# A quarter of the key norm moved from VectorE to ScalarE, with every engine's calls in a written order

**Profiler page.** The page is one execution under the profiler, slowest core; times in us unless marked ns, Lnnn a source line. Parts: engine busy times, 40 slices in busy tenths (PEclk is TensorE's granted clock), DMA queues, the critical chain, the costliest instruction groups (busy, mean ns, idle before and its releaser), DMA issues.

```text
span 299.3 us, 7760 instructions
## 1 busy us (share of the span) xinstructions
PE 274.2 (92%) x2185; PEld 246.0 (82%) x2185; DVE 269.9 (90%) x710; ACT 249.3 (83%) x1101; POOL 214.4 (72%) x355
## 2 busy tenths in 40 slices
PE   6889887989999899999998999999989999999994
PEld 5778776879888788889897889888879888789894
DVE  3668989989999999999999999999999899987893
ACT  3689968979999988999998999988988987973760
POOL 3565866757787868788778678888888666773562
PEclk9999979999999999999999999999999999999999
DMA  6998499986756475656569746656747957430012
GB/s 186 312 238 238 115 162 235 250 125 98 123 103 111 88 125 106 107 108 108 108 111 171 121 95 117 114 107 109 127 85 116 185 108 141 75 70 2 0 38 105
DMA packets 116075, 37.74 MB, mean 126 GB/s; under 512 B 106304, under 2 KB 115520, under 8 KB 116032
## 3 DMA queue, kind: packets, MB, share of 16 engines
q1 hardware_dynamic: 115744, 37.24, 62.8%
q10 hardware_dynamic: 288, 0.00, 0.0%
HBM read 9.96 MB, written 1.05 MB: 37 GB/s over the span
## 4 chain that ended last, share of the span: by engine, by line
POOL 23%; PE 22%; DVE 15%; issue 14%; ACT 13%; DMA 10%; SPq 2%; POOLq 1%; ACTq 0%; DVEq 0%
POOL rr L617 10%; ACT Q L796 5%; POOL Pq L554 4%; ACT sqj L785 4%; DVE Q L1473 3%; DMA Wvr<-in_L_xattn_Wv 3%; ACT Pr L814 3%; PE bS L1223 3%; DVE nb L1485 2%; DVE Pq L1499 2%; DMA T<-Pq 2%; POOL sse L612 2%; POOL rs L562 2%; POOL Wqr L554 2%; DMA TQ<-Q 2%
## 5 line engine op out<-in xcount | busy, mean ns | idle before, releaser
L814 ACT ACTIVATE Pr<-bS,nb 128x256 f32<-128x256 f32 x128 | 61.9, 513 | 3.8 <-DVE Pq L1499 2.8
L617 POOL TENSOR_TENSOR rr<-sse,mhalf 128x8 f32<-128x8 f32 x32 | 55.0, 1718 | 3.2 <-DVE Q L1473 0.7
L554 POOL TENSOR_SCALAR Pq<-Pr,rs 128x256 f16<-128x256 f32 x80 | 39.6, 495 | 14.6 <-DMA T<-Pq 7.3
L1485 DVE TENSOR_REDUCE nb<-bS 128x2 f32<-128x512 f32 x64 | 43.3, 676 | 1.4 <-PE bS L1041 1.4
L1039 PE MATMUL bO<-T,ch 128*128 128x256 f16 x128 | 35.2, 275 | 8.3 <-DVE Ol L1449 7.3
L1039 PE MATMUL bY<-WWh,Oh 128*128 128x256 f32 x128 | 39.3, 307 | 0.3 <-DVE Ol L1449 0.2
L1039 PE MATMUL bS<-kh,TQ 128*128 128x256 f16 x128 | 35.4, 277 | 2.2 <-DVE kl L1480 1.7
L1499 DVE SCALAR_TENSOR_TENSOR Pq<-Pr,rs,Pq 128x256 f16<-128x256 f32 x80 | 36.8, 501 | 0.1
L776 ACT ACTIVATE sqj<-bB 128x128 bf16<-128x128 f32 x128 | 35.2, 334 | 1.1 <-PE bB L1041 1.0
L1040 PE MATMUL bY<-WWl,Oh 128*128 128x256 f32 x128 | 35.7, 279 | 0.0
L1041 PE MATMUL bY<-WWh,Ol 128*128 128x256 f32 x128 | 35.7, 279 | 0.0
(11 more groups left out here) (221 smaller groups left out, 1042.3 us busy)
## 6 DMA issues: line engine op xcount, KB each, us to landing
Wqr<-in_L_xattn_Wq SPq DMA_DIRECT2D x8, 256.0 KB, 3.7
Wor<-in_L_xattn_Wo SPq DMA_DIRECT2D x2, 1024.0 KB, 8.7
Wkr<-in_L_xattn_Wk SPq DMA_DIRECT2D x8, 128.0 KB, 3.8
Wvr<-in_L_xattn_Wv SPq DMA_DIRECT2D x2, 512.0 KB, 7.6
WvT<-in_L_ffn_W_fc SPq DMA_DIRECT2D x1, 1024.0 KB, 6.4
Wor<-in_L_ffn_W_proj SPq DMA_DIRECT2D x1, 1024.0 KB, 5.5
out<-xn SPq DMA_DIRECT2D x4, 256.0 KB, 2.1
xt<-in_x SPq DMA_DIRECT2D x1, 768.0 KB, 8.4
```

What stands on the lines that cost most here:

```text
L554: last = gp.tensor_scalar(planes(n, u, 0)[:, t], tiles_p(u)[:, t], rs[u][:, t:t + 1], UNIT, ALU.mult, ALU.mult)
L617: gp.tensor_tensor(rr[:, :], sse[:, :], mhalf[:, 0:2 * UT], ALU.pow).then_inc(r_done, 1)
L814: last = act.activation(Pr[u][:, t, :], bS[u][:, t * SKV:(t + 1) * SKV], ACT.Exp, bias=nb[u][:, t:t + 1], scale=1.0, accum_out=su[u][:, t: ...
L1485: dve.tensor_reduce(nb[u][:, :], bS[u][:, :].rearrange("p (t k) -> p t k", t=QT), AX.X, ALU.max, negate=True).then_inc(nb_done[u], 1)
```

**Old kernel.**

| what | value |
| --- | --- |
| time, median of 3 | 299.86 us |
| time of the profiled execution | 301.07 us |
| its span | 299.3 us |
| TensorE matmuls busy | 274.2 us, 92% of the span |
| VectorE busy | 269.9 us, 90% |
| ScalarE busy | 249.3 us, 83% |
| GpSimd busy | 214.4 us, 72% |
| granted TensorE clock, mean | 0.994 of full speed |
| chain of waits, by engine | GpSimd 23%, TensorE 22%, VectorE 15%, issue 14%, ScalarE 13%, DMA 10% |

**Reference program.**

```python
# attention on layernorm(x)
q = (hidden_states @ Wq).reshape(B, Sq, H, D)
k = (encoder_hidden_states @ Wk).reshape(B, Skv, H, D)
v = (encoder_hidden_states @ Wv).reshape(B, Skv, H, D)
q = rmsnorm(q, gq)
k = rmsnorm(k, gk)
scores = jnp.einsum('bqhd,bkhd->bhqk', q, k) * scale
attn = jax.nn.softmax(scores, axis=-1)
out = jnp.einsum('bhqk,bkhd->bqhd', attn, v)
out = out.reshape(B, Sq, H * D)
x = x + out @ Wo
# feed-forward on layernorm(x), its weights reduced to three values a group of 64
w1 = _ternary_weight(W_fc, GROUP)
h = jnp.einsum('bsd,hd->bsh', x, w1)
h = jnp.square(jax.nn.relu(h))
hn = _rms_norm(h)
w2 = _ternary_weight(W_proj, GROUP)
x = x + jnp.einsum('bsh,dh->bsd', hn, w2)
```

**Modification.** ScalarE gets a call `k_norm`, which writes the first of the four 128-column tiles of `kn` (`KA = 1`), and VectorE's `k_norm` writes the other three and waits for ScalarE's. One wait is added in `t_scale`. The loops over the middle steps are replaced on all five queues by one line for each call, in an order that differs from step to step, and the calls before and after the loops are reordered too. The diff, with one stretch of the order of each compute engine's list and the loop that it replaces:

```diff
@@
     UT = 2 * KT
+    KA = 1
     NG = 2 * KC * HID // GROUP
...
         kn_done = sem("kn_done")
+        kna_done = sem("kna_done")
         kt_done = sem("kt_done")
...
@@ sync
-            for i in range(HEAD, STEPS - 1):
-                if i == 17:
-                    turn_w(0)
-                if i + 2 < STEPS:
-                    turn_q(i + 2)
-                turn_p(i, 0)
-                turn_p(i, 1)
-                if i == 26:
-                    turn_w(1)
...
+            turn_q(12)
+            turn_p(9, 1)
+            turn_p(10, 0)
+            turn_q(13)
+            turn_p(10, 1)
...
@@ gpsimd
-            for i in range(HEAD, TAIL):
-                if i in W1_AT:
-                    w1_home(W1_AT.index(i))
-                split_p_hi(i, 0)
-                rescale(i, 0)
-                split_p_hi(i, 1)
-                rescale(i, 1)
-                if i in CTX_AT:
-                    ctx_low(CTX_AT[i])
-                norms(i + 3)
...
+            rescale(9, 0)
+            split_p_hi(9, 0)
+            norms(12)
+            rescale(9, 1)
+            split_p_hi(9, 1)
...
@@ scalar
+
+            def k_norm(n):
+                act.wait_ge(r_done, n + 1)
+                if n >= 1:
+                    act.wait_ge(kt_done, n)
+                for j in range(KA):
+                    last = act.activation(kn[:, j, :], bB[:, j * D:(j + 1) * D], ACT.Copy, scale=rr[:, UT + j:UT + j + 1])
+                last.then_inc(kna_done, 1)
...
-            for i in range(HEAD, TAIL):
-                if i in CTX_AT:
-                    ctx_copy(CTX_AT[i])
-                square_q(i + 3)
-                o_hi(i - 1, 0)
-                if i + 3 in T_AT:
-                    ternary(T_AT[i + 3])
-                if i in T_AT:
-                    ternary_sign(T_AT[i])
-                square_k(i + 3)
-                k_hi(i + 2)
-                o_hi(i - 1, 1)
-                exps(i + 1, 0)
-                q_hi(i + 3)
-                exps(i + 1, 1)
-                if i + 1 in X_AT:
-                    x_hi(X_AT[i + 1])
...
+            exps(9, 0)
+            k_norm(11)
+            q_hi(11)
+            square_q(12)
+            square_k(12)
+            o_hi(7, 1)
+            exps(9, 1)
+            ternary_sign(2)
+            k_hi(11)
+            exps(10, 0)
+            q_hi(12)
+            o_hi(8, 0)
+            k_norm(12)
+            exps(10, 1)
...
@@ tensor
-            for i in range(HEAD, TAIL):
-                scores(i + 1, 0)
-                attend(i - 1, 0)
-                keys(i + 3)
-                turn_k(i + 2)
-                scores(i + 1, 1)
-                attend(i - 1, 1)
-                project(i - 1, 0)
-                queries(i + 4)
-                project(i - 1, 1)
-                if i + 1 in X_AT:
-                    turn_x(X_AT[i + 1])
...
+            queries(12)
+            keys(12)
+            turn_k(11)
+            attend(7, 1)
+            scores(10, 0)
+            queries(13)
+            scores(10, 1)
+            attend(8, 0)
+            project(7, 0)
+            project(7, 1)
...
@@ vector
             def k_norm(n):
-                dve.wait_ge(r_done, n + 1)
-                if n >= 1:
-                    dve.wait_ge(kt_done, n)
-                dve.tensor_tensor(kn[:, :, :], bB[:, :].rearrange("p (t d) -> p t d", t=UT),
-                                  rr[:, UT:2 * UT].unsqueeze(2).broadcast_to([P, UT, D]), ALU.mult).then_inc(kn_done, 1)
+                dve.wait_ge(kna_done, n + 1)
+                dve.tensor_tensor(kn[:, KA:UT, :], bB[:, KA * D:UT * D].rearrange("p (t d) -> p t d", t=UT - KA),
+                                  rr[:, UT + KA:2 * UT].unsqueeze(2).broadcast_to([P, UT - KA, D]), ALU.mult).then_inc(kn_done, 1)
...
                 dve.wait_ge(t_wb, c + 1)
+                if c >= 1:
+                    dve.wait_ge(t_scr, c)
                 dve.tensor_reduce(gsum[:, :], w2x, AX.X, ALU.add).then_inc(t_sum, 1)
...
-            for i in range(HEAD, TAIL):
-                k_norm(i + 2)
-                q_lo(i + 2)
-                recip(i, 1)
...
-                o_lo(i - 1, 0)
-                split_p_lo(i, 0)
-                maxes(i + 1, 1)
-                split_p_lo(i, 1)
-                o_lo(i - 1, 1)
-                if i - 1 in T_AT:
-                    t_compare(T_AT[i - 1])
-                k_lo(i + 2)
-                recip(i + 1, 0)
...
+            k_norm(11)
+            o_lo(7, 0)
+            maxes(9, 1)
+            q_lo(11)
+            split_p_lo(8, 1)
+            o_lo(7, 1)
+            split_p_lo(9, 0)
+            maxes(10, 0)
+            recip(9, 1)
+            k_lo(11)
+            maxes(10, 1)
...
```

More of the change, by code:

```diff
@@ L507, in _ @@
+            turn_q(28)
+            turn_p(26, 0)
+            turn_q(29)
+            turn_p(26, 1)
+            turn_p(27, 0)
+            turn_p(27, 1)
+            turn_q(30)
+            turn_p(28, 0)
+            turn_w(1)
+            turn_p(28, 1)
+            turn_q(31)
+            turn_p(29, 0)
+            turn_p(29, 1)
+            turn_p(30, 0)
+            turn_p(30, 1)
             turn_p(31, 0)
@@ new lines, in _ @@
+            rescale(4, 0)
+            split_p_hi(4, 0)
+            norms(7)
+            rescale(4, 1)
+            split_p_hi(4, 1)
+            ln_rstd(3, 2)
+            rescale(5, 0)
+            split_p_hi(5, 0)
+            norms(8)
+            split_p_hi(5, 1)
+            rescale(5, 1)
+            rescale(6, 0)
+            split_p_hi(6, 0)
+            norms(9)
+            rescale(6, 1)
+            split_p_hi(6, 1)
+            rescale(7, 0)
+            ctx_low(2)
+            split_p_hi(7, 0)
@@ new lines, in _ @@
+            norms(13)
+            split_p_hi(11, 0)
+            ternary(1)
+            rescale(11, 0)
+            ln_rstd(4, 3)
+            norms(14)
+            ternary(2)
+            rescale(11, 1)
+            split_p_hi(11, 1)
+            split_p_hi(12, 0)
+            rescale(12, 0)
+            norms(15)
+            rescale(12, 1)
+            split_p_hi(12, 1)
+            split_p_hi(13, 0)
+            ternary(3)
+            norms(16)
+            rescale(13, 0)
+            split_p_hi(13, 1)
@@ new lines, in _ @@
+            rescale(13, 1)
+            ternary(4)
+            rescale(14, 0)
+            split_p_hi(14, 0)
+            norms(17)
+            split_p_hi(14, 1)
+            rescale(14, 1)
+            rescale(15, 0)
+            split_p_hi(15, 0)
+            ternary(5)
+            norms(18)
+            rescale(15, 1)
+            split_p_hi(15, 1)
+            ln_rstd(5, 0)
+            ternary(6)
+            split_p_hi(16, 0)
+            rescale(16, 0)
+            norms(19)
+            split_p_hi(16, 1)
@@ new lines, in _ @@
+            rescale(16, 1)
+            split_p_hi(17, 0)
+            rescale(17, 0)
+            ternary(7)
+            norms(20)
+            rescale(17, 1)
+            split_p_hi(17, 1)
+            rescale(18, 0)
+            split_p_hi(18, 0)
+            split_p_hi(18, 1)
+            rescale(18, 1)
+            norms(21)
+            ternary(8)
+            rescale(19, 0)
+            split_p_hi(19, 0)
+            split_p_hi(19, 1)
+            rescale(19, 1)
+            norms(22)
+            ternary(9)
@@ new lines, in _ @@
+            split_p_hi(20, 0)
+            rescale(20, 0)
+            norms(23)
+            rescale(20, 1)
+            split_p_hi(20, 1)
+            split_p_hi(21, 0)
+            ln_rstd(6, 1)
+            rescale(21, 0)
+            norms(24)
+            ternary(10)
+            split_p_hi(21, 1)
+            rescale(21, 1)
+            rescale(22, 0)
+            split_p_hi(22, 0)
+            norms(25)
+            ternary(11)
+            ctx_low(3)
+            split_p_hi(22, 1)
+            rescale(22, 1)
@@ new lines, in _ @@
+            rescale(23, 0)
+            split_p_hi(23, 0)
+            norms(26)
+            rescale(23, 1)
+            split_p_hi(23, 1)
+            rescale(24, 0)
+            split_p_hi(24, 0)
+            ternary(12)
+            rescale(24, 1)
+            split_p_hi(24, 1)
+            norms(27)
+            ternary(13)
+            rescale(25, 0)
+            split_p_hi(25, 0)
+            w1_home(0)
+            w1_home(1)
+            split_p_hi(25, 1)
+            rescale(25, 1)
+            norms(28)
@@ L973, in _ @@
-            o_hi(26, 0)
+            exps(5, 0)
+            k_norm(7)
+            o_hi(3, 0)
+            q_hi(7)
+            square_q(8)
+            ternary_sign(0)
+            square_k(8)
+            exps(5, 1)
+            o_hi(3, 1)
+            k_hi(7)
+            square_q(9)
+            k_norm(8)
+            exps(6, 0)
+            o_hi(4, 0)
+            q_hi(8)
+            square_k(9)
+            ternary_sign(1)
+            o_hi(4, 1)
+            exps(6, 1)
+            ctx_copy(2)
@@ new lines, in _ @@
+            k_hi(8)
+            o_hi(5, 0)
```

(229 more changed lines are left out.)

1089 lines of the change are left out of this document (821 added, 268 removed).

**Estimate beforehand.** VectorE's queue and its order were taken to bound 40 to 240 us. About 2 us from less VectorE work and 0.5 from the order gave 299.9 - 2.5 = 297.4 us, between 293 and 302.

**Outcome.** The edit cost 1.4% of the run time.

| | time, median (range, runs) | ratio to before (95% interval) |
| --- | --- | --- |
| before | 299.53 us (299.12 to 300.55, 4) | |
| after | 304.09 us (302.92 to 304.45, 4) | 1.014 (1.010 to 1.018) |

The kernel became slower by 1.4%, some 4.4 us. The prediction was 297.4 us, between 293 and 302.

What follows compares the result with a forecast made beforehand.

Steps and rivals of the forecast that it cites:

- the cycle of the norms: Per step: rr 1.73, key norm 0.67, four squares of 0.28, 3.5 us with some key matmuls beside, where a step takes 7.3.
- VectorE's queue bounds the kernel between 40 and 240 us: VectorE, busy 190.7 of 200 us, and its queue's order bound that stretch; 128 columns fewer remove 4.2 us over 32 steps.
- perhaps 2: Of 3.5 us less VectorE work in the full stretch, perhaps 2 us arrive at the end.
- ScalarE becomes as full as the others, and the cycle of the norms has room: 40 to 240 us: one more activation a step adds 7.8 us, ScalarE reaches 188.5 of 200; the norms' cycle has room.
- The new order gives 0.5 us: Larger unknown: it can shorten TensorE's 7.3 us and VectorE's 3.2 us of waits or add some; taken as 0.5 us gained.
- The first 40 and last 60 us stay unchanged: Start and end of the kernel, outside the full stretch: no change in time assumed.
- The rival with 303 us: ScalarE's queue: new activation delays exponentials and output copies 0.1 us in each of 32 steps, VectorE returning nothing; slower: chance 0.24.

**Why the prediction was wrong.**

**Main cause.** The written order is itself 1.5% slower than the loops of before (ratio 1.015, 1.008 to 1.021, with the key norm wholly on VectorE), and moving a quarter of the key norm from VectorE to ScalarE gave nothing on top of it: the kernel with both is 1.4% slower (1.014, 1.010 to 1.018). In the old order VectorE's relief alone (three quarters of the key norm, the last quarter left out) was worth 0.5% (0.995, 0.992 to 0.998), ScalarE's load alone (a dummy call, one unused 128x128 activation a step) cost 2.4% (1.024, 1.018 to 1.029), and the move as a whole cost 2.7%. In the written order relief and load are about 0.9% each and cancel. So the measured loss has the size of the order's own. The order isn't only a loss, since with the move in place it gains 1.3% over the old one; but the two together stay behind the kernel before. Why the order costs its 1.5% is open, save for 1.4 us that the traces show at the end of the kernel.

Two terms of the forecast failed. The order was to give 0.5 us and cost 3.6, which is the larger miss. ScalarE's extra call was put at nothing, since the cycle of the norms seemed to have room; it took back all that VectorE's relief gave, which was to bring 2 us.

**"VectorE's queue bounds the kernel between 40 and 240 us": half right.** VectorE was the fullest (190.7 of 200 us), and 128 columns fewer did give time. The step's size was 0.12 us, 670 to 548 ns, where 0.13 was predicted. Of these 3.8 us 1.5 arrived with the relief alone in the old order, and about 2.7 in the new one (0.9% of 300, uncertain by some 2 us), where "perhaps 2" was said. The term was well sized. That VectorE's queue was the one that bounds the kernel doesn't follow: 32 dummy calls on the less busy ScalarE (180.7 of 200 us), which added 7.2 us to its busy time, cost 2.4% or about 7 us, nearly all of it, while 3.8 us less on VectorE brought 0.5%, less than half of it. The Trainium skill, "Perfetto Trace Analysis", "Identifying the Most-Contended Engine", says to take the engine with the highest occupancy as the bottleneck and to work on it first. The trace agrees as far as VectorE's relief goes, with its 0.5%, but the kernel reacted more strongly to ScalarE's load.

**"ScalarE becomes as full as the others, and the cycle of the norms has room": a step that failed.** That ScalarE would become as full as the others came true (187.8 of 200 us, 188.5 predicted). Its 19.3 us outside its calls were read as spare. They were waits of an in-order list: 8.9 us for `rr`, 5.6 for the attention output, 4.2 for others, in all 18.7 of the 19.3. And the largest closes a cycle: GpSimd, which makes `rr`, waited 12.6 us for ScalarE's squares. A call added ahead of the normed queries delays all that stands behind it, the next squares among it, and with them the next `rr`, so the wait comes back in the next step. The traces show it: with the dummy call alone GpSimd's wait for the squares is 16.3 us, ScalarE's for `rr` 10.0, and TensorE's for the low part of the attention output 13.2 (7.3 before). With the move in the old order, VectorE's relief included, ScalarE's busy time in that stretch grew by only 1.1 us (180.7 to 181.8), its wait for `rr` went to 11.5 us, and TensorE issued 1537 matmuls in place of 1571. The slack of 3.8 us in the cycle of the norms was counted from instruction times alone (3.5 of 7.3 us); ScalarE's other work of a step, which stands in the same list between the squares and the next key norm, was left out of the sum; in all ScalarE is busy about 6.6 of the 7.3 us (180.7 of 200). The Trainium skill, "PSUM — Partial Sum Buffer", "Engine vs sequencer instructions", says that the queues of ScalarE, VectorE and GpSimd are strict first in, first out; the trace agrees, in that ScalarE stood idle for 10.0 us in all at the dummy call, with the calls behind it still to come.

**"The new order gives 0.5 us": wrong in sign, and the larger miss.** The order by itself cost 3.6 us (303.34 against 299.73). It did shorten the waits that were named, TensorE's for the attention output from 7.3 us to 4.0 in the changed kernel and to 3.2 without the move, and VectorE's for Q from 3.2 to 1.9. It also loosened the cycle between ScalarE and GpSimd: without the move ScalarE's wait for `rr` is 1.5 us (8.9 before) and GpSimd's for the squares 7.8 (12.6 before). That fits with the move costing 2.7% in the old order and nothing measurable in the new, where ScalarE's waits shrink from 17.2 to 11.4 us as the calls are added. What the order paid with is settled only in part. From the start of the last low part of the attention output to the end the kernel takes 31.8 to 31.9 us in every trace with the last part of the lists (from about 245 us on) in the written order, and 30.4 to 30.5 in every one with it in the old order; TensorE has 197 matmuls left there in place of 189; and with the order alone ScalarE waits 6.5 us for the turn of the previous Q (1.7 before).

**"The first 40 and last 60 us stay unchanged": wrong for the end, not shown for the start.** The stretch behind the last low part of the attention output grew by 1.4 us, as said above. With only the first 48 us of the written order put back to the old one the kernel took 302.4 us (1.009, 1.005 to 1.012) against 303.3 (1.015, 1.008 to 1.021), whose intervals overlap. With only the last stretch, from about 245 us, put back it took 309.5 us (1.030): the old tail doesn't fit the new middle.

**The rival with 303 us, by which the new call delays ScalarE's other work by 0.1 us a step, came close to the number by luck.** As a mechanism it describes the move in the old order, where it was too small: 8.2 us and not 3. In the kernel as it was changed VectorE's relief did return about as much as ScalarE's load cost, and the loss is the order's.

**The hand-over.** VectorE's key norm waited 2.1 us in all for ScalarE's quarter (40 to 240 us), 4.5 us with the move in the old order. The Trainium skill, "PSUM — Partial Sum Buffer", "PSUM bank collisions raise a hardware error", says that ScalarE and VectorE must not use one PSUM bank in the same partitions at once, reads included; that is why the two parts of the key norm, both read from `bB`, can't run side by side. No run here shows it, since none had them unordered.

**What to carry to other kernels.**

Before moving work to an engine that is 90% busy, ask whom it waits for in the rest of the time. Where that engine waits for this one in its turn, as GpSimd (12.6 us) and ScalarE (8.9 us) did here, the gaps are latencies of a cycle that both are part of, and new work can lengthen the cycle. Test a move by its halves, the relief alone and the load alone (a dummy call in the right place is enough): in the old order they were worth -0.5% and +2.4%, which says that the move can't pay there. Such values hold for the order in which they were measured, since in the written one they were about 0.9% each. A new order for several queues is a change of its own: time it without the work that it was made for, and don't judge parts of it by splicing old and new lists, which made the kernel up to 12% slower than before here.

**What the hardware showed that was not expected.**

ScalarE's 128x128 copy with a scale took 368 ns (median) from PSUM in float32 and 403 ns from SBUF into bfloat16:

```profile
...
L999 ACT ACTIVATE kn<-bB,rr x32: 363/368/529, 15.3 to 246.0; 128x128 f32<-128x128 f32 x32
L2109 DVE TENSOR_TENSOR kn<-bB,rr x32: 535/549/559, 15.7 to 247.5; 128x384 f32<-128x384 f32 x32
...
```

The 403 ns are the dummy call's, on the constant tile in SBUF, that was timed as ScalarE's load alone. The output types differ, so the 35 ns are not the source's alone. The Trainium skill, "VectorE: DVE Perf Modes", "The TRN2 errata — SBUF-src ops pay a fixed extra latency per instruction", says that VectorE and ScalarE operations that read SBUF pay a fixed extra time; the trace agrees in direction. So the load test was somewhat heavier than the call that it stands for, 403 against 368 ns.

TensorE's granted clock fell to half (1.2 in place of 2.4 GHz) for about 3.4 us in the profiled execution of before, from about 39.5 us on, after TensorE had waited 2.0 us for `kn` and gone on at 38.2 us:

```profile
...
40.00:44.00 4.00, 4.00 (x24) 3.39 (x23) 2.79 (x9) 2.25 (x14) 3.49 (x7) 0.63 1.22 183
...
```

The changed kernel had no such stretch (granted clock 1.00 in all windows up to 270 us) and was slower all the same. Among 16 runs of the kernel before, the 8 with a mean clock of 0.997 or more had a median of 299.1 us, the 8 with 0.994 or less 299.5 us; among 22 others it was 300.3 us (8 runs) and 300.4 us (14). So runs at the lower mean clock were longer by less than half a microsecond; which stretch lowered the clock in each of them isn't recorded.
